# Edge output, final norm, gate, positions and scatter of a token group inside the next group's stage of the last layer

### What does this kernel compute?

```python
xn = layernorm(x)                                   # x: 3125 x 256
def gnn(x, src, dst, W, b):                         # 50,000 edges (sorted by dst) and self loops
    h = x @ W
    out = segment_sum(norm[:, None] * h[src], dst) + b
    return leaky_relu(out, 0.2)
def mix(x):                                         # 4 layers, width 256, 8 heads, hidden width 1024
    for i in range(4):
        h = layernorm(x, ln1_g[i], ln1_b[i])
        x = x + linear_attn(h, Wq[i], Wk[i], Wv[i], Wo[i], bo[i])  # k: softmax over all tokens
        h = layernorm(x, ln2_g[i], ln2_b[i])
        x = x + (gelu(h @ W1[i] + b1[i]) @ W2[i] + b2[i])
    return x
x = x + gnn(xn) + mix(xn)
t = layernorm(x)                                    # the final norm
idx = argmax(softmax(t @ gate_w + gate_b)); prb = the probability of idx   # 8 experts
pos = running count of tokens sent to idx           # tokens past capacity 489 get no expert output
y = expert[idx](t) * prb                            # relu(t @ w1 + b1) @ w2 + b2, hidden width 1024
x = x + nan_to_num(y)
```

### What was edited?

The edges are laid out in 420 columns, 28 for each of the 15 stages of layers 0 to 2, where there were 400, 20 for each of 20 stages; 7 slots of two columns hold gathered rows in place of 5. Layer 3 is written out by itself (`final=True`) and has no `pair`, no `collect` and, for its results, no split transposes and no key maxima. Its key loop and the stages of groups 0 to 3 take in the edge output (`edge_mm`, `edge_out`), and GpSimd adds it and the input to the tokens. The stage of group g takes in the transposes, logits, choice and positions of group g - 1, and GpSimd scatters that group's rows after it. The last group alone is done behind the layer. The one-hot is compared from f16 values in pairs in place of an f32 column. The bias products of a layer move from its start into the first stage of the layer before.

```diff
-    EI = EW // (L * G)
+    EI = EW // ((L - 1) * G)
+    EB = 20
     NP_ = EI // 2
     NQ = NP_ // 2
-    SLOTS = 5
+    SLOTS = 7
...
+    ITS = (L - 1) * G
...
+    BIAS_AT = range(3, 3 + NF // 2 + 2)
...
-    P_AT = ((0, 1, 2), (3, 4), (5, 6), (7, 8), (9,))
+    P_AT = ((0, 1, 2), (3, 4, 5), (6, 7, 8), (9, 10, 11), (12, 13))
+    C_AT = ((0,), (1, 2), (3,), (4, 5), (6,))
+    LG_AT = range(4, 4 + TG)
+    GN_AT = range(5, 5 + TG)
+    GN_KV = range(5, 5 + TG)
+    RA_AT = (10, 12)
+    POS_AT = 14
+    RH_AT = 9
...
         @ sync engine
-            sp.wait_ge(y_mm, L * T + 1)
+            sp.wait_ge(gb_free, 1)
...
+            def residual(g):
+                sp.wait_ge(v_sum, g)
+                spread(sp, XR, x_t[:, g * TG:(g + 1) * TG, :], P, xr_in)
+
+            def prewrite(g):
+                sp.wait_ge(x2_done, ITS * TG + (g + 1) * TG + 1)
+                spread(sp, o_t[:, g * TG:(g + 1) * TG, :], X[:, g * TG:(g + 1) * TG, :], P, out_done)
+
+            residual(0)
+            residual(1)
+            residual(2)
+            prewrite(0)
+            residual(3)
+            prewrite(1)
+            residual(4)
+            sp.wait_ge(q_mm, L * T)
+            load1(1)
+            load2(1)
+            prewrite(2)
             sp.wait_ge(gn_mm, T)
             load1(0)
             load2(0)
             sp.dma_start(EB1.rearrange("p (e f) -> p e f", e=EX), A["ffn_vec"].rearrange("e p f -> p e f")).then_inc(eb_in, 16)
             sp.dma_start(ERF.rearrange("p (e d) -> p e d", e=EX), A["ffn_rows"].rearrange("e r d -> r e d")).then_inc(eb_in, 16)
-            for g in range(G):
-                sp.wait_ge(xt_done, (g + 1) * TG)
-                spread(sp, o_t[:, g * TG:(g + 1) * TG, :], X[:, g * TG:(g + 1) * TG, :], P, out_done)
-            sp.wait_ge(scattered, 16 * T)
+            prewrite(3)
+            prewrite(4)
...
-            with pool.Fori(0, L * G) as it:
+            with pool.Fori(0, ITS) as it:
...
-            pool.wait_ge(x2_done, L * T + 1)
+            def add_input(g):
+                pool.wait_ge(v_done, g + 1)
+                pool.wait_ge(xr_in, 32 * (g + 1))
+                pool.tensor_tensor(GV, GV, XR, ALU.add).then_inc(v_sum, 1)
+
+            def add_residual(g):
+                pool.wait_ge(v_sum, g + 1)
+                pool.wait_ge(z2_done, ITS * TG + (g + 1) * TG)
+                x = X[:, g * TG:(g + 1) * TG, :]
+                pool.tensor_tensor(x, x, GV, ALU.add).then_inc(xv_done, 1)
+
+            def number(g):
+                b = slice(g % 2 * TG, (g % 2 + 1) * TG)
+                if g >= 2:
+                    pool.wait_ge(scattered[g % 2], 16 * TG * (g // 2))
+                step(pool.iota(ROW[:, b, RW - 2:RW].bitcast(f32), [[P, TG], [0, 1]], base=g * TG * P - N, channel_multiplier=1,
+                               allow_small_or_imprecise_dtypes=True))
+
+            def scatter(g):
+                pool.wait_ge(route_done, g + 1)
+                pool.wait_ge(row_done, 2 * (g + 1))
+                for j in range(TG):
+                    t = g * TG + j
+                    pool.indirect_dma_start(out=BUF, out_offset=bass.IndirectOffsetOnAxis(ap=SIX[:, t:t + 1], axis=0),
+                                            in_=ROWI[:, g % 2 * TG + j, :], in_offset=None, bounds_check=EX * CP - 1,
+                                            oob_is_err=False).then_inc(scattered[g % 2], 16)
+
+            pool.wait_ge(zero_in, 16 * ZD)
+            pool.wait_ge(stage_free, L + 1)
             for g in range(G):
-                pool.wait_ge(xr_in, 96 if g < 3 else 32 * G)
-                pool.tensor_tensor(XR[g % 3], XR[g % 3], X[:, g * TG:(g + 1) * TG, :], ALU.add).then_inc(xr_sum, 1)
-
-            pool.wait_ge(km_read, (L + 1) * G * 2 * KD)
-            pool.iota(ROW[:, :, RW - 2:RW].bitcast(f32), [[P, T], [0, 1]], base=-N, channel_multiplier=1,
-                      allow_small_or_imprecise_dtypes=True).then_inc(tok_done, 1)
-            pool.wait_ge(tok_done, 1)
-            pool.wait_ge(route_done, 1)
-            pool.wait_ge(row_done, T + 1)
-            pool.wait_ge(zero_in, 16 * ZD)
-            for t in range(T):
-                pool.indirect_dma_start(out=BUF, out_offset=bass.IndirectOffsetOnAxis(ap=SIX[:, t:t + 1], axis=0),
-                                        in_=ROWI[:, t, :], in_offset=None, bounds_check=EX * CP - 1,
-                                        oob_is_err=False).then_inc(scattered, 16)
+                add_input(g)
+                add_residual(g)
+                if g >= 2:
+                    scatter(g - 2)
+                number(g)
+            scatter(G - 2)
+            scatter(G - 1)
...
         @ scalar engine
+                    if not first and final and u in T1_AT:
+                        token_columns((g - 1) * TG + u - T1_AT[0])
+                    if not first and final and u == RH_AT:
+                        row_high(g - 1)
...
+                if not first and final:
+                    gate(g - 1)
...
         @ vector engine
+            def edge_out(t):
+                j = t % TG
+                dve.wait_ge(gn_mm, t + 1)
+                if j == 0 and t:
+                    dve.wait_ge(xv_done, t // TG)
+                dve.scalar_tensor_tensor(GV[:, j, :], (PH if t < TG else PC)[0][0:P, 0:D], DO[:, t:t + 1], GNB,
+                                         ALU.mult, ALU.add).then_inc(gn_read, 1)
+                if j == TG - 1:
+                    dve.wait_ge(gn_read, t + 1)
+                    dve.scalar_tensor_tensor(GV, GV, 0.2, GV, ALU.mult, ALU.max).then_inc(v_done, 1)
...
+            def chosen(g, part):
+                r = lambda n: R1[:, n, g * TG:(g + 1) * TG]
+                if part == 0:
+                    dve.wait_ge(lg_mm, (g + 1) * TG)
+                    if g == 0:
+                        cf(dve.memset(CNT, 0.0))
+                    cf(dve.tensor_copy(LG, PC[1][0:P, g * TG * EX:(g + 1) * TG * EX].rearrange("p (t e) -> p t e", e=EX)))
+                    cf(dve.tensor_reduce(r(0), LG, AX.X, ALU.max))
+                    dve.tensor_tensor(L2, LG, bc(r(0)), ALU.subtract).then_inc(top_done, 1)
+                    cf(dve.tensor_tensor(L1, LG, bc(r(0)), ALU.is_equal))
+                    cf(dve.tensor_tensor(L1, L1, be(IOC[:, :]), ALU.mult))
+                    cf(dve.tensor_reduce(r(1), L1, AX.X, ALU.max))
+                else:
+                    cf(dve.tensor_tensor(LG, L1, bc(r(1)), ALU.is_equal))
+                    dve.tensor_copy(OE[:, g * TG:(g + 1) * TG, :], LG).then_inc(oe_done, 1)
+                    cf(dve.tensor_tensor(L1, LG, be(IOE[:, :]), ALU.mult))
+                    cf(dve.tensor_reduce(r(3), L1, AX.X, ALU.add))
+
+            def placed(g):
+                r = lambda n: R1[:, n, g * TG:(g + 1) * TG]
+                c = slice(g * TG, (g + 1) * TG)
+                dve.wait_ge(pos_mm, g + 1)
+                pos = PC[1][0:P, 256:256 + TG * EX].rearrange("p (t e) -> p t e", e=EX)
+                cf(dve.tensor_tensor(L1, pos, LG, ALU.mult))
+                cf(dve.tensor_reduce(r(4), L1, AX.X, ALU.add))
+                cf(dve.tensor_scalar(r(5), r(4), float(C), None, ALU.is_le))
+                cf(dve.scalar_tensor_tensor(r(0), r(4), -1.0, r(3), ALU.add, ALU.add))
+                cf(dve.tensor_scalar(r(1), r(5), -BIG, BIG, ALU.mult, ALU.add))
+                cf(dve.tensor_tensor(SIX[:, c], r(0), r(1), ALU.add))
+                dve.sem_inc(route_done, 1)
+                cf(dve.tensor_reduce(CNG, LG.rearrange("p t e -> p e t"), AX.X, ALU.add))
+                cf(dve.tensor_tensor(CNT, CNT, CNG, ALU.add))
+                dve.tensor_copy(CNH, CNT)
+
+            def weighed(g):
+                r = lambda n: R1[:, n, g * TG:(g + 1) * TG]
+                dve.wait_ge(es_done, g + 1)
+                cf(dve.tensor_reduce(r(2), L2, AX.X, ALU.add))
+                cf(dve.reciprocal(r(2), r(2)))
+                dve.tensor_copy(ROW[:, g % 2 * TG:(g % 2 + 1) * TG, 2 * D:2 * D + 2].bitcast(f32), r(2).unsqueeze(2)).then_inc(row_done, 1)
...
+                    if final and not last and u - 1 in GN_AT:
+                        edge_out((g + 1) * TG + u - 1 - GN_AT[0])
+                    if not first and final and u - 1 == RH_AT:
+                        row_low(g - 1)
+                    if not first and final and u in RA_AT:
+                        chosen(g - 1, RA_AT.index(u))
...
-                    collect(it, j)
+                    if not final:
+                        for c in C_AT[j]:
+                            collect(it, c)
+                    if not first and final and j == 1:
+                        placed(g - 1)
+                    if last and final and j < KD:
+                        low1(0, j)
...
+                if not first and final:
+                    weighed(g - 1)
...
-                dve.tensor_tensor(OH[:, :, :], IOTA[:, 0:W].unsqueeze(1).to_broadcast([128, EI, W]),
```

(138 more changed lines are left out.)

357 lines of the change are left out of this document (152 added, 205 removed).

### What did one profiled run look like?

How to read it: one execution, slowest core, us unless ns; L and a number is a source line. 1 busy time by engine, 2 the same in 40 slices (tenths; PEclk the granted TensorE clock), 3 DMA queues, 4 the chain that set the end, 5 groups by cost and what they waited for, 6 DMA issues and landing times.

```text
span 1940.4 us, 38117 instructions
## 1 busy us (share of the span) xinstructions
PE 1499.1 (77%) x11915; PEld 1209.7 (62%) x11915; DVE 1342.4 (69%) x4149; ACT 772.0 (40%) x1750; POOL 699.6 (36%) x817
## 2 busy tenths in 40 slices
PE   0576968888796888878788887887888855619996
PEld 0454657777665777766577776566777744607774
DVE  7774778887467888755678885568888556506775
ACT  0784434443232444433244443324444300307773
POOL 2003204444400444450024446101444621165887
PEclk9999989999898999988899999789999976559998
DMA  4004301111210111130011112000111234045431
GB/s 118 1 0 129 115 1 56 55 55 53 81 45 1 52 51 50 52 93 16 30 34 52 51 52 84 27 12 18 51 51 52 67 68 128 9 137 152 142 104 30
DMA packets 71503, 115.08 MB, mean 59 GB/s; under 512 B 20413, under 2 KB 51509, under 8 KB 71340
## 3 DMA queue, kind: packets, MB, share of 16 engines
q0 software_dynamic: 33936, 68.55, 12.7%
q1 hardware_dynamic: 37404, 44.50, 7.8%
HBM read 97.79 MB, written 17.78 MB: 60 GB/s over the span
## 4 chain that ended last, share of the span: by engine, by line
PE 40%; DVE 21%; issue 19%; POOL 10%; ACT 6%; DMA 2%; DVEq 2%; POOLq 0%; SPq 0%; ACTq 0%
PE PA L1466 18%; POOL GB L587 7%; PE PH L1466 6%; DVE HLB L1078 2%; DVE QR L1041 2%; PE PC L1704 2%; PE PC L1561 2%; PE PH L1493 1%; DVE HLB L1419 1%; PE PH L1718 1%; PE PA L1805 1%; POOL dispatched L618 1%; PE PT L1532 1%; ACT HHB L730 1%; PE PC L1686 1%
## 5 line engine op out<-in xcount | busy, mean ns | idle before, releaser
L587 POOL DMA_INDIRECT GB<-node_table,IB x400 | 413.9, 1035 | 96.2 <-issue 91.9
L1466 PE MATMUL PH<-Z2B,W1H 128*128 128x250 f16 (+2 forms) x1536 | 343.8, 312 | 30.4 <-DVE Z2B L1070 20.0
L585 POOL TENSOR_TENSOR PPAD<-PPAD 128x1 f32<-128x1 f32 x200 | 41.7, 209 | 800.4 <-PE PC L1704 785.1
L1466 PE MATMUL PA<-W2H,HHB 128*125 128x256 f16 (+1 forms) x928 | 254.6, 274 | 1.2 <-DVE HLB L1419 0.3
L1466 PE MATMUL PA<-W2L,HHB 128*125 128x256 f16 (+1 forms) x928 | 254.1, 274 | 0.0
L1466 PE MATMUL PA<-W2H,HLB 128*125 128x256 f16 (+1 forms) x928 | 254.1, 274 | 0.0
L1466 PE MATMUL PH<-Z2B,W1L 128*128 128x375 f16 (+2 forms) x768 | 239.8, 312 | 0.0
L1466 PEld LDWEIGHTS PH<-Z2B,W1H 128*128 128x128 f16 x1536 | 145.5, 98 | 113.0 <-issue 26.1
L713 ACT ACTIVATE Z2B<-PT 128x250 f16<-128x250 f32 x100 | 34.6, 379 | 403.9 <-PE PT L1619 403.6
L725 ACT ACTIVATE HFB<-PH,B1C 128x375 f32<-128x375 f32 (+1 forms) x320 | 164.7, 520 | 55.0 <-PE PH L1466 33.6
L1078 DVE TENSOR_TENSOR HLB<-HFB,HHB 128x375 f16<-128x375 f32 (+1 forms) x320 | 150.2, 481 | 37.9 <-ACT HHB L730 36.3
(11 more groups left out here) (297 smaller groups left out, 3717.3 us busy)
## 6 DMA issues: line engine op xcount, KB each, us to landing
AB<-in_L_ffn_w SPq DMA_DIRECT2D x8, 1024.0 KB, 8.2
ZB<-in_L_ffn_w SPq DMA_DIRECT2D x8, 1024.0 KB, 7.9
GB<-node_table,IB POOLq DMA_INDIRECT x400, 2.8
SW<-in_L_mix_W SPq DMA_DIRECT2D x4, 1024.0 KB, 8.1
HHB<-in_L_mix_W SPq DMA_DIRECT2D x4, 1024.0 KB, 6.3
dispatched<-OH POOLq DMA_DIRECT2D x16, 249.9 KB, 8.4
QTB<-dispatched SPq DMA_DIRECT2D x8, 451.5 KB
X<-in_x SPq DMA_DIRECT2D x5, 560.0 KB
```

The lines of the kernel that those rows point to most:

```text
L585: pool.tensor_tensor(PPAD[:, 2 + q:3 + q], PPAD[:, 0:1], PPAD[:, 1:2], ALU.add)
L587: pool.indirect_dma_start(out=GB[:, s, i, :], out_offset=None, in_=TAB, in_offset=bass.IndirectOffsetOnAxis(ap=IB[:, 2 * q + i:2 * q + i + ...
L1466: ins = pe.matmul(o, st(a, c), mv(b, c), start=(start and n == 0), stop=(stop and n == 3 * k - 1), **kw)
```

### How fast was the old version?

| | before |
|---|---|
| time, median of 3 runs | 1943.9 us (1943.15 to 1944.8) |
| the profiled execution: its time, its span | 1942.19 us, 1940.4 us |
| TensorE (PE) matmuls busy | 1499.1 us, 77% |
| VectorE (DVE) busy | 1342.4 us, 69% |
| ScalarE (ACT) busy | 772.0 us, 40% |
| GpSimd (POOL) busy | 699.6 us, 36% |
| from 1340 to 1500 us (stages of layer 3): PE, DVE busy, granted clock | 139.49 us, 132.62 us, 0.99 |
| from 1563 to 1635 us: PE, DVE busy, granted clock | 36.77 us, 49.21 us, 0.73 |
| from 1635 to 1720 us: PE, DVE busy, granted clock | 43.10 us, 36.26 us, 0.50 |

### Did it help?

The edit cost 0.83% of the run time.

| | before | after |
|---|---|---|
| time, median | 1943.93 us (1943.15 to 1944.8) | 1961.48 us (1952.84 to 1963.71, 4 runs) |
| ratio, 95% interval | | 1.0083 (1.0055 to 1.0111) |
| the profiled execution, its span | 1942.19 us, 1940.4 us | 1952.84 us, 1951.1 us |
| mean granted clock of it | 0.916 | 0.906 |

The kernel became 0.8% slower. The profiled execution of after is the fastest of its four; the two slowest, at 1963.7 and 1963.5 us, had mean granted clocks of 0.900 and 0.901. What the traces compare is therefore a difference of 10.7 us, not of 17.5.

The account below looks back on a forecast made before the run. The prediction took one serial tail of 177 us between layer 3's last residual sum and the first expert matmul to bound the kernel. Sum: 1944 - 137 (tail) + 31 (pairs) + 17 (layer 3) - 5 (bias, clock) = 1850 us, range 1826 to 1875.

Parts of the forecast that it names:

- The tail: Behind layer 3, last residual sum to first expert matmul: 177 us would shrink to about 40 us, taking away 137 us.
- the allowance of 10 us: Layer 3: 10 us added for TensorE waiting in order on VectorE's reads, within the layer's forecast growth of 17 us.
- 7 us of added work: Layer 3: edge tiles 21, logits 18, positions 3 us added; pairs 25 and key maxima about 10 us removed.
- The pairs: Layers 0 to 2: four more pairs in each of 15 stages, at 0.51 us each, would cost 31 us.
- 28 gathers: Stages of layers 0 to 2: gathers at 1.035 us each, 29 us in a stage, should stay hidden.
- The bias products: Layer starts: the bias products leave them and the experts start with a warmer clock, together about 5 us back.
- The rival named for a slower kernel: Fuller stages stall, TensorE behind late gathers or VectorE's reads, 7 us in each of 20 stages: about 1990 us; chance 0.03.

### Why was the prediction wrong?

The prediction was 1850 us, in a range of 1826 to 1875; measured were 1961.5 us against 1943.9 before, ratio 1.0083 (1.0055 to 1.0111).

**The tail came out as forecast, in part by luck.** It was forecast that about 40 us would remain between the last residual sum of layer 3 and the first expert matmul, where 177 us stood, so that 137 us would go. In the trace of after 41.3 us remain, and 135.7 us went. Norm, transposes and logits took 13.8 us where 13 were forecast, and 10.6 us lay behind the last scatter where 10.5 were. Choice, positions and weights took 7.5 us where 9 were forecast, but the four further scatter starts 9.4 us where 6 were, and these two misses partly cancel.

**The step that failed is the allowance of 10 us for TensorE waiting in order on VectorE's reads in layer 3**, which together with the moved work was to make the layer 17 us longer. It became 88 us longer from its context to its last residual sum. The main cause is a ring. The edge tiles of a stage share one PSUM bank, so each edge matmul waits until VectorE has read the tile before; VectorE, in its own order, does that only after the low part of the unit before last, which waits for ScalarE's copy, which comes after the GELU of the last unit, which waits for TensorE. Around the five edge tiles of each of four stages a unit that had taken about 1.3 us took mostly 5 to 7 us (5.16 us in one turn of stage 2). In stages 1 to 3 TensorE waited 26.8 us for these reads, and the first-matmul phases grew from 20 to 48 us.

With the read moved one unit earlier in VectorE's order and nothing left out, the kernel took 1902.9 us; with the edge tiles in two PSUM banks in addition 1898.3 us, 63 us less than the changed kernel, and the three phases 32.5 to 35.4 us. With the same matmuls and the same number of VectorE operations, but no wait, it took 1914.7 us.

The ring is not all of it. With it gone the layer was still 26.5 us longer (301.2 us against 274.7), where 7 us of added work had been priced, 17 with the allowance. Five edge tiles kept TensorE busy for 5.2 to 5.5 us, so about 1.07 us each where 0.86 had been taken, which was their distance on VectorE. The query transposes waited 19.0 us in three stages, against 4.6 in the kernel before, behind VectorE's low rows and choice of expert. And five edge tiles stand ahead of layer 3's context: that stretch grew by 1.9 us where those of layers 1 and 2 shrank by 6.9 and 6.8.

**The waiting also cost clock.** In the first-matmul phases of stages 1 to 3 of layer 3 the granted clock was 0.92, 1.00 and 1.00 before, 0.85, 0.76 and 0.72 after, and 0.90, 0.85 and 0.81 with two banks; TensorE's busy time for the same instructions in the third went from 33.1 to 26.9 us. The Trainium skill, page "TensorE: Matmul & The Clock Gate", section "HAM oscillation — how this bites in real kernels", describes idle gaps between bursts of matmuls after which the next burst starts at the lower clock. The trace agrees for these phases, where the clock rose as the waits went. In the first stages of layers 0 to 2, told below, the same gaps came with a fall in some executions and without one in another.

**The pairs were priced by TensorE alone.** A pair is the matmuls of two gathered edge columns. It was forecast that four more pairs in each of 15 stages would cost 0.51 us each, 31 us in all, and that 28 gathers, 29 us a stage, would stay hidden. In stages 0 to 2 of the layers the second-matmul phase grew by 1.5 to 1.7 us where 2.0 was forecast. In stages 3 and 4 it grew by 4.2 us, and by 8.3 us in the last stage of layer 2, where all edges are padding that reads one row: with spread rows in the padding that stage fell by 4.1 us again. A stage's average of gather time says little: the last seven pairs can only be gathered once slots come free, that is within that phase, at 2.6 us a pair, 18 us for seven. With seven of these 14 gathers left out of the kernel with two banks, and all matmuls kept, the phases of stages 3 and 4 fell from 17.5 and 20.1 to 24.2 us to 12.9 and 15.1 us, and the kernel from 1898.3 to 1859.6 us, some 8 us of which are a spread between executions. The six phases grew by 29.5 us in all from before to after (4.2 us in five of them and 8.3 us in the sixth), where 12 were forecast.

**The bias products gave nothing back.** About 5 us were forecast for them and the experts' clock. In the traces the stretch up to the context of layers 1 and 2 became 6.8 to 6.9 us shorter, but the first-matmul phase of each first stage of layers 0 to 2, where the small products now stand between the units, grew from 16.7 to 26.4 us. Most of that is clock. With the same instructions this phase came out in three lengths: 19.9 us at a granted clock of 1.00 (layer 0 in the trace with two banks), 26.4 us at 0.74, and 29.7 us at 0.65 (layers 1 and 2 in that same trace). So the products themselves cost 3.2 us, and the lower clock 6.5 us more in each of the three layers of the changed kernel. In layer 1 of the changed kernel TensorE was idle three times for 1.0 to 1.3 us between 641 and 648 us, at 0.98 from 644 to 651 us; from 651 to 658 us the granted clock was then 0.50, its level of 1.2 GHz, though TensorE was busy for 7.00 of the 7.00 us. In layer 0 with two banks the same three gaps stand ahead of the same products, and the clock did not fall. Why it falls there in some cases and not in others stays open, and no run undid this part alone. The experts' stretch took 201.7 us where it was 200.9.

**The rival named for a slower kernel, stalls of TensorE in order behind VectorE's added reads and late gathers, was the right mechanism**, with its chance set far too low at 0.03. It was priced at 7 us in each of 20 stages. It came, added work included, as 25 to 30 us in each of four stages and as 4 to 8 us in six others.

What stays open is why executions of the changed kernel lie about 10 us apart (1952.8 to 1963.7 us), and those of its variants by up to 20 us. What is shown goes with the clock: the slower executions of the changed kernel had the lower mean clock, the first stages of layers 0 to 2 took 19.9, 26.4 or 29.7 us as said, and in two traces with the same layer 3 the first-matmul phases of its stages 2 and 3 took 32 us in one, at 0.89, and 35 us in the other, at 0.85 and 0.81. Gains of less than about 10 us are therefore read from the stage that an edit touches, and not from the whole time.

### What carries over to other kernels?

Before work of another chain is put between the units of a software pipeline, write down for one turn which engine waits for which, with the depth of each buffer: a tile in one buffer, read late in a busy engine's order, ties all engines to one turn a unit, and then the sum of latencies counts and not the busiest engine. Here moving that read by one unit was worth 59 us, read from the two medians. Price prefetched transfers by the phase in which their slots come free, not by the mean of the stage. And read the granted clock beside each wait on TensorE: here 26.8 us of waits went together with 15.2 us of longer matmuls.

### What did the runs show of the hardware?

In layer 3 the granted clock rose as TensorE's waits went: with the same 168 or 169 matmuls the phases had 0.72 to 0.85 with the ring and 0.81 to 0.90 without it, and 0.94 where the waits for query transposes had fallen too, from 19.0 to 8.7 us (then 162 or 163, as the positions stood elsewhere). Gaps alone do not settle it: in layer 1 of the changed kernel it was 0.50 from 651 to 658 us, with TensorE busy all the time among f32 products of 128x1, behind three gaps of 1.0 to 1.3 us, and in layer 0 with two banks it stayed at 1.00 behind the same three gaps.

VectorE and GpSimd slowed each other down. While GpSimd added two 125x1280 f32 arrays in 4.00 us, a VectorE operation on 125x40 elements (`L1209`) took 2.42 us in the trace of after; with two banks, where the two did not meet, the same operation took 0.20 us. There the add, 2.93 us long, met the low rows (`L1196`, 125x1280) instead, and they took 4.17 us in place of 1.48. Either way VectorE loses 2.1 to 2.7 us in a stage just ahead of the low parts for which the query transposes wait. That this comes from the add is read from the times alone, as no run took the add away.

And gathers whose 128 rows are all the same row of the table kept the DMA engines busy longer for the same work: with the padding reading row 0 the share was 0.73 of 24.1 us in the stage's second-matmul phase, with spread rows 0.32 of 20.1 us, so 17.6 against 6.4 us.
